# New engine orders, engine shares and PSUM bank homes for an eight-core block of two attentions, an MLP and a gated attention

## What was changed

The four lists, the bank homes, the blank matmuls and the order of the stores are replaced; no function is edited. On TensorE the same 120 steps stand in another order. GpSimd goes from 54 to 50 steps: it gives up twelve (`W.B_kv1.0`, `A.off1.0`, `A.sub3.0`, `A.off1.1`, `A.sub0.1`, `C.cTlo.0`, `B.off1.0`, `B.off3.0`, `B.off2.1`, `B.sub3.1`, `B.sub1.1`, `M.zTlo.0`) to VectorE and takes eight from it (`W.B_kv0.0`, `A.off0.0`, `A.off0.1`, `W.C_v0.0`, `B.off2.0`, `B.sub2.0`, `B.sub2.1`, `B.sub0.1`). VectorE goes from 124 to 127 steps, ScalarE from 86 to 87. Blank matmuls: 12 + 3 + 3 become 12 + 3 + 4 + 2. The list of bank homes is left out below.

```diff
@@ -38,66 +38,66 @@
 
 ORDERS = {engine: [(step[:-2], int(step[-1])) for step in steps.split()] for engine, steps in {
     "pe": """
-        A.zT.0 A.Q1.0 A.K0.0 A.K1.0 A.Q0.0 A.zT.1 A.V.0 A.S0.0 A.S1.0 B.V.0 A.Q1.1 A.K0.1 A.K1.1 A.Q0.1 A.V.1 B.K1.0
-        A.T3.0 A.S0.1 B.K0.0 A.S1.1 A.T2.0 A.T1.0 A.T0.0 A.O1.0 A.O0.0 B.K1.1 B.V.1 A.oT.0 A.T0.1 B.K0.1 A.T3.1
-        A.T1.1 A.AO.0 A.T2.1 C.cT.0 A.O0.1 A.O1.1 C.cT.1 A.oT.1 C.K1.0 B.zT.0 A.AO.1 B.Q0.0 B.Q1.0 C.K0.1 C.K1.1
-        B.S0.0 B.S1.0 B.zT.1 C.V.1 B.Q0.1 B.Q1.1 C.V.0 B.T1.0 B.S1.1 B.S0.1 B.T0.0 B.T2.0 B.T3.0 B.O0.0 B.O1.0
-        C.K0.0 B.oT.0 B.T2.1 B.AO.0 B.T3.1 B.T0.1 B.T1.1 B.O1.1 B.O0.1 M.zT.0 B.oT.1 B.AO.1 M.H2.0 M.H3.0 M.H0.0
-        M.zT.1 M.H1.0 M.Y0.0 M.H1.1 M.Y1.0 M.H0.1 M.H2.1 M.Y2.0 M.H3.1 M.Y3.0 M.Y0.1 C.xT.0 M.Y1.1 C.Q1.0 M.Y2.1
-        C.Q0.0 M.Y3.1 C.S1.0 C.xT.1 C.S0.0 C.Q0.1 C.Q1.1 C.T3.0 C.S1.1 C.T2.0 C.S0.1 C.T1.0 C.O1.0 C.T0.0 C.T3.1
-        C.O0.0 C.T2.1 C.oT1.0 C.T0.1 C.O1.1 C.T1.1 C.AO1.0 C.oT1.1 C.O0.1 C.oT0.0 C.AO1.1 C.oT0.1 C.AO0.0 C.AO0.1
+        A.zT.0 A.Q0.0 A.K1.0 A.K0.0 A.Q1.0 A.V.0 A.zT.1 A.S0.0 A.S1.0 A.Q0.1 B.V.1 A.V.1 A.Q1.1 B.K1.1 B.K0.1 A.K1.1
+        A.K0.1 A.T3.0 B.K1.0 A.S0.1 A.T1.0 B.K0.0 A.S1.1 A.T2.0 B.V.0 A.T0.0 A.O1.0 A.T0.1 A.O0.0 A.T3.1 A.oT.0
+        A.T2.1 A.T1.1 A.AO.0 A.O0.1 C.cT.0 A.O1.1 A.oT.1 C.cT.1 B.zT.0 A.AO.1 B.Q1.0 B.Q0.0 C.K1.0 C.K0.1 B.S0.0
+        B.S1.0 B.zT.1 C.V.1 B.Q1.1 B.Q0.1 C.K0.0 C.V.0 B.S1.1 B.T0.0 B.T1.0 B.S0.1 B.T3.0 B.T2.0 B.O0.0 B.O1.0
+        C.K1.1 B.oT.0 B.T2.1 B.AO.0 B.T3.1 B.T0.1 B.T1.1 B.O1.1 B.O0.1 B.oT.1 M.zT.0 B.AO.1 M.H1.0 M.H0.0 M.H2.0
+        M.zT.1 M.Y0.0 M.H3.0 M.H0.1 M.Y1.0 M.H2.1 M.H3.1 M.Y2.0 M.H1.1 M.Y3.0 M.Y0.1 C.xT.0 M.Y1.1 C.Q0.0 M.Y2.1
+        C.Q1.0 M.Y3.1 C.S0.0 C.xT.1 C.S1.0 C.Q1.1 C.Q0.1 C.T0.0 C.S1.1 C.T1.0 C.S0.1 C.T3.0 C.O0.0 C.T2.0 C.T2.1
+        C.O1.0 C.T3.1 C.T0.1 C.T1.1 C.O1.1 C.oT1.0 C.O0.1 C.oT1.1 C.oT0.0 C.AO1.0 C.oT0.1 C.AO1.1 C.AO0.0 C.AO0.1
     """,
     "act": """
-        G.tanh.0 A.zT.0 A.K0.0 B.cThi.0 A.K1.0 W.B_kv.0 B.cThi.1 A.V.0 A.zT.1 B.V.0 A.Q1.1 A.K0.1 A.K1.1 W.C_v.0
-        W.C_k.0 A.Q0.1 B.K1.0 A.T3.0 A.V.1 B.K0.0 A.T2.0 A.T1.0 A.T0.0 W.C_q.0 W.M_1.0 G.C_o.0 B.K1.1 B.V.1 A.oT.0
-        A.T3.1 A.T0.1 B.K0.1 A.T1.1 A.T2.1 C.cT.0 C.cThi.0 W.C_o.0 C.cT.1 A.oT.1 C.K1.0 B.zT.0 B.Q0.0 B.Q1.0 C.K0.1
-        C.K1.1 B.zT.1 C.V.1 B.Q0.1 B.Q1.1 C.V.0 B.T1.0 B.T0.0 B.T2.0 B.T3.0 C.K0.0 B.oT.0 B.T2.1 B.T3.1 B.T0.1
-        B.T1.1 B.oT.1 M.H0.0 M.zThi.1 M.H1.0 M.H2.0 M.H3.0 M.H0.1 M.H1.1 M.H2.1 M.H3.1 C.Q1.0 C.Q0.0 C.xT.1 C.Q0.1
-        C.Q1.1 C.T3.0 C.T2.0 C.T1.0 C.T0.0 C.T3.1 C.T2.1 C.oT1.0 C.T0.1 C.T1.1 C.oT1.1 C.oT0.0
+        G.tanh.0 A.zT.0 A.Q0.0 B.cThi.0 A.K0.0 W.B_kv.0 B.cThi.1 A.V.0 A.zT.1 A.Q0.1 B.V.1 W.C_k.0 A.V.1 A.Q1.1
+        B.K1.1 A.K1.1 A.K0.1 A.T3.0 B.K1.0 W.M_1.0 G.C_o.0 B.K0.0 A.T1.0 A.T2.0 W.C_q.0 A.T0.0 B.K0.1 A.T0.1 W.C_o.0
+        B.V.0 A.oT.0 A.T2.1 A.T1.1 A.T3.1 W.C_v.0 C.cT.0 C.cThi.0 A.oT.1 C.cT.1 B.zT.0 C.cThi.1 B.Q1.0 B.Q0.0 C.K1.0
+        B.zT.1 C.V.1 B.Q1.1 B.Q0.1 C.K0.0 C.V.0 B.T0.0 B.T1.0 B.T3.0 B.T2.0 C.K1.1 B.oT.0 B.T2.1 B.T3.1 B.T0.1
+        B.T1.1 M.zT.0 M.H0.0 M.H1.0 M.H2.0 M.zThi.1 M.H3.0 M.H0.1 M.H1.1 M.H2.1 M.H3.1 C.xT.0 C.Q1.0 C.xT.1 C.Q1.1
+        C.Q0.1 C.T0.0 C.T1.0 C.T3.0 C.T2.0 C.T2.1 C.T3.1 C.T0.1 C.T1.1 C.oT1.0 C.oT1.1 C.oT0.0 C.oT0.1
     """,
     "dve": """
-        A.ln.0 A.off.0 small.0 A.norm.0 A.ln.1 A.Q1.0 A.norm.1 B.cTlo.0 A.Q0.0 W.B_kv0.0 C.ln.0 A.mask0.0 B.off.0
-        A.mask3.0 A.mask2.0 A.off2.0 A.mask1.0 A.off3.0 A.max3.0 B.off.1 A.max1.0 A.off0.0 A.max0.0 C.off.0 A.max2.0
-        C.ln.1 A.mask1.1 A.mask0.1 A.off0.1 A.mask3.1 C.off.1 A.max0.1 A.mask2.1 A.O1.0 A.O0.0 A.max3.1 A.max1.1
-        A.max2.1 A.sub1.1 W.M_10.0 C.norm.1 C.norm.0 A.AO.0 B.ln.0 A.O0.1 A.O1.1 B.norm.0 W.C_o0.0 W.M_11.0 C.cThi.1
-        W.C_q0.0 A.AO.1 B.ln.1 W.C_v0.0 B.norm.1 B.mask1.0 B.mask0.0 B.mask3.0 B.max1.0 B.mask2.0 B.max0.0 B.off2.0
-        B.max2.0 B.sub2.0 B.max3.0 B.mask2.1 B.mask0.1 B.mask1.1 B.mask3.1 B.max2.1 B.O0.0 B.O1.0 B.sub2.1 B.max3.1
-        B.max1.1 B.max0.1 B.sub0.1 B.AO.0 M.ln.0 B.O1.1 M.norm.0 B.O0.1 M.zT.0 M.zThi.0 B.AO.1 M.ln.1 M.norm.1
-        M.zT.1 M.zTlo.1 M.Y3.0 C.xT.0 C.xTlo.0 M.Y3.1 C.mask2.0 C.mask3.0 C.xTlo.1 C.max3.0 C.mask1.0 C.max2.0
-        C.mask0.0 C.max1.0 C.max0.0 C.mask3.1 C.max3.1 C.mask2.1 C.max2.1 C.mask0.1 C.max0.1 C.O1.0 C.mask1.1
-        C.max1.1 C.sub1.1 C.oT1lo.0 C.O1.1 C.O0.0 C.AO1.0 C.oT1lo.1 C.O0.1 C.oT0lo.0 C.oT0.1 C.oT0lo.1 C.AO0.0
-        C.AO1.1 C.AO0.1
+        A.ln.0 small.0 A.off.0 A.norm.0 A.ln.1 A.K1.0 B.cTlo.0 A.norm.1 A.Q1.0 W.B_kv1.0 A.mask1.0 A.mask0.0
+        A.mask2.0 A.off2.0 A.max2.0 A.off1.0 A.mask3.0 A.off3.0 A.max3.0 A.sub3.0 C.ln.0 B.off.0 A.max1.0 C.off.0
+        C.ln.1 B.off.1 A.mask0.1 A.max0.0 A.mask1.1 A.off1.1 A.mask3.1 A.max0.1 A.mask2.1 A.sub0.1 A.max3.1 A.O1.0
+        A.max2.1 A.O0.0 A.max1.1 A.sub1.1 W.M_10.0 C.norm.0 C.off.1 W.C_o0.0 A.AO.0 A.O0.1 B.ln.0 A.O1.1 C.norm.1
+        B.norm.0 W.C_q0.0 W.M_11.0 C.cTlo.0 A.AO.1 B.ln.1 C.K0.1 B.norm.1 B.mask0.0 B.mask2.0 B.mask1.0 B.off1.0
+        B.max1.0 B.max0.0 B.mask3.0 B.off3.0 B.max3.0 B.max2.0 B.mask2.1 B.mask3.1 B.off2.1 B.mask0.1 B.max2.1
+        B.O0.0 B.O1.0 B.mask1.1 B.max0.1 B.max3.1 B.sub3.1 B.max1.1 B.sub1.1 B.AO.0 M.ln.0 B.O1.1 B.O0.1 M.norm.0
+        B.oT.1 M.zThi.0 M.zTlo.0 B.AO.1 M.ln.1 M.norm.1 M.zT.1 M.zTlo.1 M.Y3.0 C.xTlo.0 C.Q0.0 M.Y3.1 C.mask1.0
+        C.mask0.0 C.xTlo.1 C.max0.0 C.max1.0 C.mask3.0 C.mask2.0 C.max3.0 C.max2.0 C.mask2.1 C.mask3.1 C.max2.1
+        C.max3.1 C.mask0.1 C.max0.1 C.mask1.1 C.max1.1 C.sub1.1 C.O1.0 C.O0.0 C.O1.1 C.oT1lo.0 C.O0.1 C.oT1lo.1
+        C.oT0lo.0 C.AO1.0 C.oT0lo.1 C.AO1.1 C.AO0.0 C.AO0.1
     """,
     "pool": """
-        zero.A.0 zero.B.0 A.rstd.0 zero.B.1 zero.A.1 A.rstd.1 W.B_kv1.0 B.cTlo.1 C.rstd.0 A.res.0 A.res.1 A.off1.0
-        A.sub3.0 A.sub1.0 W.C_k0.0 A.sub2.0 A.sub0.0 A.off1.1 A.off3.1 A.sub0.1 A.off2.1 A.sub3.1 C.rstd.1 A.sub2.1
-        B.res.0 B.rstd.0 C.cTlo.0 C.cTlo.1 B.res.1 B.rstd.1 B.off1.0 B.off0.0 B.sub1.0 B.off3.0 B.sub0.0 B.sub3.0
-        B.off2.1 B.off1.1 B.off3.1 B.off0.1 B.sub3.1 B.sub1.1 M.res.0 M.rstd.0 M.zTlo.0 M.res.1 M.rstd.1 C.sub3.0
-        C.sub2.0 C.sub1.0 C.sub0.0 C.sub3.1 C.sub2.1 C.sub0.1
+        zero.A.0 zero.B.0 A.rstd.0 zero.A.1 zero.B.1 A.rstd.1 W.B_kv0.0 B.cTlo.1 A.res.0 A.res.1 A.sub2.0 W.C_k0.0
+        A.off0.0 C.rstd.0 A.sub1.0 C.rstd.1 A.off0.1 A.sub0.0 A.off3.1 A.off2.1 A.sub3.1 A.sub2.1 W.C_v0.0 B.res.0
+        B.rstd.0 C.cTlo.1 B.res.1 B.rstd.1 B.off0.0 B.off2.0 B.sub1.0 B.sub0.0 B.sub3.0 B.sub2.0 B.off3.1 B.off0.1
+        B.sub2.1 B.off1.1 B.sub0.1 M.res.0 M.rstd.0 M.res.1 M.rstd.1 C.sub0.0 C.sub1.0 C.sub3.0 C.sub2.0 C.sub2.1
+        C.sub3.1 C.sub0.1
     """,
 }.items()}
 
 
 HOMES = """
...
 """.split()
 
 
-WARM = {("A.zT", 0): 12, ("A.Q1", 0): 3, ("B.AO", 1): 3}
+WARM = {("A.zT", 0): 12, ("A.Q0", 0): 3, ("A.oT", 1): 4, ("B.oT", 1): 2}
 
 PARTED = ["M.zT", "C.xT", "C.oT0", "C.oT1"]
 PARTED_WEIGHTS = ["B_kv", "C_k", "C_v", "M_1", "C_q", "C_o"]
 
-STORES = "1.0 0.0 1.1 0.1"
+STORES = "1.0 1.1 0.0 0.1"
 
 
 ATT = "ABC"
```

More of the change, by code:

```diff
@@ L81 @@
 HOMES = """
[L82 to L91, removed]
+    A.zT.0:0 A.Q0.0:1 A.K1.0:2 A.K0.0:3 A.Q1.0:4 A.V.0:5 A.zT.1:6 A.S0.0:70 A.S1.0:12 A.Q0.1:3 B.V.1:4 A.V.1:5
@@ new lines @@
+    A.Q1.1:0 B.K1.1:6 B.K0.1:7 A.K1.1:1 A.K0.1:3 A.T3.0:4 B.K1.0:2 A.S0.1:50 A.T1.0:6 B.K0.0:1 A.S1.1:34
+    A.T2.0:2 B.V.0:5 A.T0.0:0 A.O1.0:4 A.T0.1:1 A.O0.0:6 A.T3.1:2 A.oT.0:3 A.T2.1:0 A.T1.1:7 A.AO.0:4 A.O0.1:1
+    C.cT.0:6 A.O1.1:5 A.oT.1:3 C.cT.1:0 B.zT.0:7 A.AO.1:2 B.Q1.0:4 B.Q0.0:1 C.K1.0:6 C.K0.1:5 B.S0.0:30
+    B.S1.0:72 B.zT.1:4 C.V.1:1 B.Q1.1:6 B.Q0.1:5 C.K0.0:3 C.V.0:7 B.S1.1:40 B.T0.0:1 B.T1.0:6 B.S0.1:25 B.T3.0:3
+    B.T2.0:7 B.O0.0:4 B.O1.0:1 C.K1.1:0 B.oT.0:6 B.T2.1:3 B.AO.0:2 B.T3.1:7 B.T0.1:4 B.T1.1:1 B.O1.1:5 B.O0.1:0
@@ L92 @@
+    B.oT.1:6 M.zT.0:3 B.AO.1:7 M.H1.0:2 M.H0.0:4 M.H2.0:1 M.zT.1:5 M.Y0.0:06 M.H3.0:3 M.H0.1:7 M.H2.1:4 M.H3.1:2
+    M.H1.1:1 M.Y0.1:53 C.xT.0:7 C.Q0.0:1 C.Q1.0:4 C.S0.0:06 C.xT.1:2 C.S1.0:71 C.Q1.1:4 C.Q0.1:3 C.T0.0:5
+    C.S1.1:60 C.T1.0:2 C.S0.1:41 C.T3.0:3 C.O0.0:7 C.T2.0:5 C.T2.1:6 C.O1.0:2 C.T3.1:0 C.T0.1:3 C.T1.1:4
+    C.O1.1:5 C.oT1.0:6 C.O0.1:1 C.oT1.1:0 C.oT0.0:2 C.AO1.0:3 C.oT0.1:4 C.AO1.1:7 C.AO0.0:5 C.AO0.1:6
 """.split()
-WARM = {("A.zT", 0): 12, ("A.Q1", 0): 3, ("B.AO", 1): 3}
+WARM = {("A.zT", 0): 12, ("A.Q0", 0): 3, ("A.oT", 1): 4, ("B.oT", 1): 2}
```

## The computation

```python
# x, ctx: (64, 64, 256) fp32; 16 heads of 16
def attention(q, k, v, mask):
    scores = einsum('bhqd,bhkd->bhqk', q, k) / sqrt(16)
    scores = scores * mask - 10000.0 * (1.0 - mask)
    return einsum('bhqk,bhkd->bhqd', softmax(scores), v)

q, k, v = split(layernorm(x, ln1) @ w_qkv + b_qkv, 3)             # A: self-attention
x = x + merge(attention(q, k, v, mask_1x1)) @ w_ao + b_ao
q = layernorm(x, ln2) @ w_q + b_q                                   # B: cross-attention
k, v = split(ctx @ w_kv + b_kv, 2)
x = x + merge(attention(q, k, v, mask_B)) @ w_co + b_co
x = x + gelu(layernorm(x, ln3) @ w1 + b1) @ w2 + b2                 # M: MLP
a = layernorm(ctx, gamma, beta)                                     # C: gated cross-attention
o = softmax(where(mask_BxS, (x @ Wq.T) @ (a @ Wk.T).T / 4, -inf)) @ (a @ Wv.T)
return x + tanh(gate) * (merge(o) @ Wo.T)
```

## Baseline

| | before |
|---|---|
| time, median of 3 runs | 131.16 us (130.5 to 131.45) |
| the profiled execution's own time | 130.93 us |
| its span on the slowest core | 128.6 us (cores: 127.0 to 128.6) |
| busy TensorE / VectorE / ScalarE / GpSimd | 93% / 69% / 54% / 50% of the span |
| granted clock of TensorE, mean by core | 0.976 to 0.989 |

### Profiler output for the unedited kernel

The page is one execution under the profiler, slowest core; times in us unless marked ns, Lnnn a source line. Parts: engine busy times, 40 slices in busy tenths (PEclk is TensorE's granted clock), DMA queues, the critical chain, the costliest instruction groups (busy, mean ns, idle before and its releaser), DMA issues.

```text
span 128.6 us, 2998 instructions; the slowest of 8 cores (127.0 to 128.6 us)
## 1 busy us (share of the span) xinstructions
PE 119.4 (93%) x1154; PEld 103.5 (81%) x1154; DVE 88.8 (69%) x185; ACT 69.2 (54%) x136; POOL 64.3 (50%) x69
## 2 busy tenths in 40 slices
PE   5879999899999999999978889999999998898991
PEld 2258898698998889999966769999998987687981
DVE  0638799999999997998899837420024039898682
ACT  4036969887989869496464160460620222935510
POOL 7672595996994748699966336000000002973000
PEclk9999999888899999999999999999999999999999
DMA  3999896997100000000000000000000000000013
GB/s 75 179 307 299 148 280 188 284 320 289 38 0 0 5 0 0 3 5 0 5 0 0 0 0 5 0 0 5 0 0 0 0 0 3 5 0 0 5 41 122
DMA packets 4333, 8.40 MB, mean 65 GB/s; under 512 B 736, under 2 KB 1888, under 8 KB 4064
## 3 DMA queue, kind: packets, MB, share of 16 engines
q1 hardware_dynamic: 4176, 8.06, 22.1%
q10 hardware_dynamic: 144, 0.15, 0.3%
HBM read 7.69 MB, written 0.52 MB: 64 GB/s over the span
## 4 chain that ended last, share of the span: by engine, by line
PE 71%; DMA 9%; DVE 7%; SPq 4%; issue 3%; POOL 2%; ACT 1%; DVEq 0%
PE banks L437 18%; PE banks L467 11%; PE banks L453 10%; PE banks L506 9%; PE banks L493 9%; DMA maskB<-in_mask_Bx1xSxS_ff 9%; PE banks L483 9%; PE banks L407 3%; PE banks L519 2%; DVE prob L853 2%; DVE prob L840 2%; DVE rmax L849 1%; SPq L333 1%; POOL prob L1058 1%; SPq L343 1%
## 5 line engine op out<-in xcount | busy, mean ns | idle before, releaser
L1064 POOL TENSOR_TENSOR prob<-prob,rmax 128x512 f32<-128x512 f32 x19 | 21.0, 1117 | 31.0 <-DVE rmax L849 30.7
L650 ACT ACTIVATE prob<-banks 128x512 f32<-128x512 f32 x24 | 13.7, 598 | 9.5 <-PE banks L493 9.1
L849 DVE TENSOR_REDUCE rmax<-prob 128x8 f32<-128x512 f32 x24 | 15.9, 679 | 0.5 <-POOL prob L1058 0.2
L493 PE MATMUL banks<-consts,prob 128*128 128x128 f32 x96 | 14.3, 286 | 1.5 <-DVE prob L853 1.1
L467 PE MATMUL banks<-w_M,prob 128*128 128x256 f32 x64 | 15.0, 379 | 0.0
L493 PEld LDWEIGHTS banks<-consts,prob 128*128 128x128 f32 x96 | 10.9, 144 | 3.2 <-DVE prob L853 1.6
L881 DVE TENSOR_TENSOR tok_odd<-banks,x_and_bias 128x256 f32<-128x256 f32 x4 | 1.7, 425 | 16.1 <-PE banks L467 16.1
L467 PEld LDWEIGHTS banks<-w_M,prob 128*128 128x128 f32 x64 | 11.6, 190 | 1.3
L667 ACT ACTIVATE prob<-banks,consts 128x256 f32<-128x256 f32 x16 | 6.3, 477 | 11.4 <-PE banks L437 11.4
L1058 POOL TENSOR_TENSOR prob<-prob,maskB_off 128x512 f32<-128x512 f32 x7 | 9.3, 1349 | 1.7 <-DVE prob L840 1.6
L483 PE MATMUL banks<-k_AC,q 64*128 64x128 f32 x128 | 9.4, 291 | 0.4 <-issue 0.4
(11 more groups left out here) (153 smaller groups left out, 289.9 us busy)
## 6 DMA issues: line engine op xcount, KB each, us to landing
w_M<-in_w_M SPq DMA_DIRECT2D x2, 1024.0 KB, 17.5
ctx_feat<-in_ctx_features SPq DMA_DIRECT2D x2, 256.0 KB, 8.2
w_B_kv<-in_w_B_kv SPq DMA_DIRECT2D x1, 512.0 KB, 9.1
z_ctx<-in_ctx SPq DMA_DIRECT2D x2, 256.0 KB, 11.9
out<-tok_even SPq DMA_DIRECT2D x4, 128.0 KB, 1.8
brow<-in_rows SPq DMA_DIRECT2D x1, 384.0 KB, 11.3
tok_even<-in_x SPq DMA_DIRECT2D x2, 128.0 KB, 3.4
w_A_q<-in_w_A_q SPq DMA_DIRECT2D x1, 256.0 KB, 3.6
```

The source lines that it names most:

```text
L493: last = nc.tensor.transpose(b[:, n * P:(n + 1) * P], prob[u][:, r, n, :], ident[:, :])
L650: nc.scalar.activation(prob[u][:, r, :, :].rearrange("p n k -> p (n k)"), b, ACT.Exp).then_inc(exped[u][r], 1)
L849: nc.vector.tensor_reduce(rmax[u][:, r, :], by_row(u, r), AX.X, ALU.max).then_inc(piece_step[u][r], 1)
L1064: nc.gpsimd.tensor_tensor(p3, p3, rmax[u][:, r, :].unsqueeze(2).broadcast_to([P, BL * TILE, S]), ALU.subtract).then_inc(piece_step[u][r], 1)
```

## Timing with the edit

Change in run time: +0.89%.

The change makes the kernel slower by 0.9%: 131.8 us (median of 18 runs, 131.33 to 132.51) against 130.66 us for the kernel before in 18 runs taken beside them, ratio 1.0089 (95% interval 1.0064 to 1.0114). Timed once more beside the experiments it took 131.89 us against 130.72 us, ratio 1.0076 (1.0049 to 1.0102). The ratios leave out the runs in which one die ran longer at a lower granted clock, so they are not the quotients of the medians.

A forecast was written before the change was run, and what follows sets the result against it. TensorE was taken as the bound, busy 119.4 of 128.6 us; about 1.5 us of waits removed, less 0.5 us for blanks, gave about 1 us off 131.16 us: 130.2 us, between 127.8 and 132.8 us.

The forecast's parts named there:

- The premise: VectorE's SBUF-only steps wait for GpSimd: a 0.68 us step took 1.45 us, some 0.8 us lost at 67.24 us.
- The term of the gain: TensorE's named waits for VectorE's row-maximum subtractions and normalisations total 2.2 us; about 1.5 us expected to go.
- The term of the blanks: On TensorE, three more blank matmuls (21 for 18) add about 1 us at most, counted as 0.5 us.
- the sum: About 1.5 us of TensorE waits removed against 0.5 us of blanks: a gain of about 1 us off 131.16 us.
- strongest way to the other side: VectorE late between attentions, new TensorE waits of 2 to 3 us, 133 us; slower by over 1%: chance 0.25.

## Looking back

### Why the prediction was wrong

The prediction was 130.2 us, a gain of about 1 us off 131.16 us; measured were 131.8 us against 130.66 us, inside its range of 127.8 to 132.8 us but on the other side.

**The premise was right for VectorE, and left out GpSimd.** It said that VectorE's SBUF-only steps stand for GpSimd, 1.45 us for a step of 0.68 us, and that the new order would have less of it. The time that such steps take beyond 0.69 us each fell from 3.2 to 4.3 us per core to 1.2 to 2.1 us. But the step of 0.68 us, at 21.49 us, did not stand alone, as the prediction read it: GpSimd began a step 0.16 us behind it, and that one took 1.66 us, for 1.28 us elsewhere. The step of 1.45 us had begun 0.14 us behind one of GpSimd. In both places the engine that came second took longer. In the new order more of this falls on GpSimd: the time that its own offset and subtraction steps take beyond their usual length was 2.3 to 2.4 us per core before and is 3.2 to 3.6 us now.

```profile
21.65 1.66 POOL L1058 TENSOR_TENSOR prob<-prob,maskA_off 128x512 f32<-128x512 f32 x1 [1.23 <-DVE prob L840]
```

**The term of the gain was right in what it named.** Of 2.2 us of named waits of TensorE for VectorE about 1.5 us were expected to go. On every core of the change the wait for subtractions is at most 0.2 us, for 1.1 us before, and those for normalisations, 0.8 and 0.3 us on the slowest core before, are not listed.

**The term of the blanks was wrong, and small.** It counted 0.5 us of added work for three more blank matmuls. Without the six blanks that stand at new places TensorE stands 0.99 us in the place of four of them, and the next step starts as late (2.11 us after the start of the step before, 2.15 us with them). They cost nothing there; whether they keep the granted clock up is open.

**The step that failed is that the sum set only those two terms against each other,** 1.5 us of waits that go against 0.5 us of blanks, and took the rest as unchanged. A new order of 120 steps takes away some waits and makes others, and the sum priced only those to be removed. The records show it: TensorE's waits and blanks together, the start and the end of the span included, came to 14.0 to 15.1 us per core before and come to 14.3 to 15.9 us now, although the named waits went. Nor did its busy time stay: on four cores at a granted clock of 0.98 all matmuls but the blanks take 114.2 us, for 113.5 us before, with the arithmetic unchanged. The prediction had new waits only as its strongest way to the other side, at 133 us, put to VectorE at the turn from one attention to the next. The direction was that; the place was inside the first attention, and TensorE's own order had a part in it.

**The main cause is the new order of the first attention.** With the old lists up to its second output projection and the new ones behind, the kernel took 129.69 us, 0.9911 of the kernel before (0.9881 to 0.9941); with the new lists up to there and the old ones behind it took 132.45 us, 1.0131 (1.0087 to 1.0174); the change beside them 131.89 us, 1.0076. The new first attention costs 2.2 us with the new rest and 1.7 us with the old one; the new rest alone gains 1.0 us. At a like granted clock the stretch up to that projection takes 41.1 and 40.7 us on the two dies, for 39.7 and 39.2 us with the old lists and the same rest, although one projection of 0.71 us has moved out of it. The last attention takes 20.5 us, for 21.1.

**What stands in that stretch.** TensorE's timeline shows new waits there. On every core: about 1.0 us of blanks and up to 0.1 us of wait ahead of the turn of the second unit's result, which was one wait of 0.28 us. The kernel before, core 5, where a turn (L407) fills the place of the blanks:

```profile
39.92 2.06 PE L506 MATMUL banks<-v_AC,prob 128*64 128x34 f32 x64
41.91 0.65 PE L407 MATMUL banks<-consts,z_ctx 128*128 128x128 f32 x4
42.84 0.63 PE L519 MATMUL banks<-consts,o 128*128 128x128 f32 x4 [0.28 <-issue]
```

On some cores, other ones in each run: ScalarE reaches the split of a weight before its DMA has landed, and what stands behind it in its list comes late. ScalarE and TensorE on core 5 of the change, the split, the two exponentials behind it, and the values step that needs them:

```profile
29.65 1.92 ACT L566 ACTIVATE w_hi_M<-w_M 128x2048 fp32r<-128x2048 f32 x1 [1.80 <-DMA w_M<-in_w_M]
...
32.98 1.08 ACT L650 ACTIVATE prob<-banks 128x512 f32<-128x512 f32 x2
...
34.15 1.13 PE L506 MATMUL banks<-v_AC,prob 128*64 128x34 f32 x32 [1.17 <-issue]
```

The kernel before reached that split at 30.8 to 32.0 us and no core stood for a weight in its profile. The Trainium skill says in "PSUM — Partial Sum Buffer", section "Engine vs sequencer instructions", that the queue of ScalarE is strictly first in, first out. The trace agrees: the exponentials start at 32.98 us, behind the split that started at 29.65 us.

**How the loss divides is settled only in part.** On the four cores at a granted clock of 0.98 the stretch has 2.7 us of waits and blanks, for 1.6 us with the old lists and the same rest, and its other matmuls take 38.3 us for 38.1 us, although 0.7 us of projection has gone. That is some 1.1 us of waits and blanks and some 0.9 us of matmuls that take longer; on the other four cores it is 1.7 and 0.5 us. Part of the longer matmuls can be read off the timelines: the old list does the two values steps of a unit one behind the other, 2.06 us for both, and the new one parts them, 1.13 us each. These shares are counted from the records, and no run was made for either.

With the MLP weight landing earlier no core stood for it, and the kernel took 131.58 us, 1.0066 of the kernel before for 1.0076: some 0.1 us is that wait, and at most some 0.6 us by the intervals. Moving the split back in ScalarE's list alone only carried the wait, 1.54 us, to the output projection, and the stretch became longer, 45.2 us for 43.7 us on cores at 0.83. The old fillers put back into TensorE's and ScalarE's lists made the kernel slower, 136.25 us, since VectorE's new list normalises the second context later and TensorE stood 3.2 us for it.

### What to carry over

A named wait that a new order removes is no gain until the waits that it makes are priced too; where the bounding engine is busy for 93% of the span, the cheapest check is to join the old order of one stage to the new order of the next, which here found both the loss and a kernel faster than either (129.69 us). Standing that a new order takes from one engine can turn up on another, here from VectorE on GpSimd, so count it on both. A copy or split that waits for a DMA holds up all that stands behind it on its engine; here that was worth some 0.1 us of the time, and moving the split alone cost more than it saved. The lists of the engines belong together: the split moved back on ScalarE alone made the first attention 1.5 us longer, and the fillers put back without VectorE's normalisation made the kernel 4.6 us slower than the change (1.0431 for 1.0076).

### What the runs showed of the hardware

After the wait of 3.24 us in the kernel with the fillers put back, the granted clock on core 0 was 0.59 on average over the next 7.5 us and 1.00 behind them, and an output projection that takes 1.89 us on core 2 at 1.00 took 2.99 us. The kernel took 136.25 us, 1.0431 of the kernel before for 1.0076 with the change, some 4.6 us more; no run parts the wait from the lower clock behind it.

One chip granted two to six of its cores about 0.83 as the mean of the run, 0.81 from about 14 us on, and the kernel before took 143.44 us there for 130.7 us elsewhere. At that clock the gain of the new rest did not show: 143.4 us with the old first attention and the new rest.

In the kernel before, a subtraction of VectorE begun 0.14 us behind one of GpSimd took 1.45 us, for 0.69 us with GpSimd idle, and a step of GpSimd begun 0.16 us behind one of VectorE took 1.66 us, for 1.28 us elsewhere.
